# Moving a softmax subtraction and a normalisation of a small attention layer from VectorE to GpSimd

## What was changed

From job 2 of layer a on, VectorE takes the greatest score and signals a new semaphore; GpSimd subtracts it in place, at slots 24 and 29 of its own order, ahead of the products with the values of tiles 0 and 1. The multiplication by the reciprocals of the sums is made by GpSimd at slot 40. VectorE no longer waits for its own maximum there, so it has two links of its chain fewer for each job. ScalarE's and TensorE's orders, the waits of their instructions and the product buffers are unchanged.

```diff
+            def a_subtract(m, g):
+                pool.wait_ge(a_max_ready, m * 2 + (g + 1 - A_AHEAD * 2))
+                rows = slice(g * 2 * AH, (g + 1) * 2 * AH)
+                nc.gpsimd.tensor_tensor(a_s[:, rows, :], a_s[:, rows, :],
+                                        a_max[:, rows].rearrange("p (h o) -> p h o", o=1)
+                                        .to_broadcast([P, 2 * AH, AH]), ALU.subtract).then_inc(a_s_ready, 1)
+
+            def a_normalise(m):
+                pool.wait_ge(a_prod_used, pool_products(m) + (2 * NT + 2))
+                pool.wait_ge(a_rec_ready, m + 1)
+                o = s_o[:, :, :].rearrange("p t (h d) -> p (t h) d", d=AD)
+                nc.gpsimd.tensor_tensor(o, o, a_rec[:, :].rearrange("p (h o) -> p h o", o=1)
+                                        .to_broadcast([P, NT * AH, AD]), ALU.mult).then_inc(s_o_ready, 1)
...
                     for t in range(NT):
                         if e == G_SCORES[t]:
                             a_scores_step(m, t)
+                    for g in range(2):
+                        if e == A_SOFTMAX[g]:
+                            a_subtract(m, g)
                     for t in range(NT):
                         if e == G_VALUES[t]:
                             a_values_step(m, t)
+                    if e == A_NORMALISE:
+                        a_normalise(m)
...
                 rows = slice(g * 2 * AH, (g + 1) * 2 * AH)
+                if top is a_max:
+                    nc.vector.reduce_max(top[:, rows], a_s[:, rows, :], AX.X).then_inc(a_max_ready, 1)
+                    return
                 links.link(nc.vector.reduce_max(top[:, rows], a_s[:, rows, :], AX.X))
...
-                    if e == A_NORMALISE:
-                        a_normalise(m)
```

More of the change, by code:

```diff
@@ L221, in bass_hybrid_attention_ffn_kernel @@
         a_own_summed = sem("a_own_summed")
+        a_max_ready = sem("a_max_ready")
         a_s_ready = sem("a_s_ready")
@@ L888, in bass_hybrid_attention_ffn_kernel @@
         F_LINKS = 5
-        A_LINKS = 4
+        A_LINKS = 2
+        START_A_LINKS = 4
         REST_LINKS = len(REST_SOFTMAX)
-        START_LINKS = 2 * A_LINKS - REST_LINKS + len(OWN_SCORES) + len(OWN_VALUES)
-        A_HEAD_LINKS = 2 + sum(e < UNITS for e in A_SOFTMAX)
+        START_LINKS = 2 * START_A_LINKS - REST_LINKS + len(OWN_SCORES) + len(OWN_VALUES)
+        A_HEAD_LINKS = 2
         B_LINKS = 9
```

## The program it belongs to

```python
# layer a, after a layer norm; h = t = 16 heads, d = 8
scores = einsum('bshd,bstd->bsht', Q, K) / sqrt(8)
attn   = softmax(scores, axis=-1)
out    = einsum('bsht,bstd->bshd', attn, V).reshape(b, s, 128)
a(x)   = out @ Wfc.T
# ffn: attention over 512 rows in 8 heads of 64, the best 3 of 8 heads kept by a gate
x = x + a(ln(x));  x = x + ffn(ln(x));  x = x + b(ln(x));  x = x + ffn(ln(x))
```

## Where the time went without the edit

| what | before |
|---|---|
| median time (lowest to highest) | 1212.85 us (1212.69 to 1212.91) |
| the profiled execution: its time, its span | 1212.49 us, 1210.7 us |
| busy share of the span: PE, DVE, ACT, POOL | 92%, 71%, 70%, 37% |
| chain that ended last, share by engine | PE 70%, DVE 18%, issue 5%, ACT 4%, POOL 1% |
| busy in 300 to 370 us (layer a beside the ffn): PE, DVE, ACT, POOL | 65.46, 57.80, 50.25, 43.72 us of 70 |
| busy in 650 to 720 us (layer b beside the ffn): PE, DVE, ACT, POOL | 69.58, 44.34, 52.73, 11.52 us of 70 |
| granted TensorE clock in both stretches | 1.00 |

### Profiler output for the unedited kernel

One profiled execution on the slowest core, in us unless ns is written; L12 is line 12 of the kernel. 1 busy time (PEld: TensorE's weight loads), 2 busy tenths in 40 slices (PEclk: granted clock), 3 DMA queues, 4 the chain that ended last, 5 costly groups with the idle time before them and its releaser, 6 DMA issues.

```text
span 1210.7 us, 21089 instructions
## 1 busy us (share of the span) xinstructions
PE 1112.8 (92%) x6568; PEld 783.7 (65%) x6568; DVE 856.8 (71%) x1663; ACT 848.5 (70%) x2002; POOL 445.4 (37%) x280
## 2 busy tenths in 40 slices
PE   3258999898999989899999999999999999999998
PEld 1145567575766757566776777677677767767675
DVE  7898886969779696986656666665666657565543
ACT  4056776767678677767868786886868688686774
POOL 7754955838386593840212112021211202121100
PEclk8579999999999999999999999999999999999999
DMA  4013232233233133233323332332343233234340
GB/s 122 0 44 82 49 88 69 62 87 80 57 80 84 46 87 87 52 79 87 74 58 87 87 72 58 95 82 56 87 95 81 51 93 87 54 85 96 88 96 10
DMA packets 56597, 88.85 MB, mean 73 GB/s; under 512 B 8552, under 2 KB 15216, under 8 KB 56560
## 3 DMA queue, kind: packets, MB, share of 16 engines
q1 hardware_dynamic: 56560, 88.38, 31.0%
HBM read 3.68 MB, written 2.10 MB: 5 GB/s over the span
## 4 chain that ended last, share of the span: by engine, by line
PE 70%; DVE 18%; issue 5%; ACT 4%; POOL 1%; DVEq 0%; DMA 0%; ACTq 0%; POOLq 0%
PE heads_out L1441 15%; PE turned L1426 14%; PE scores L1418 8%; PE scores L1419 7%; PE side L1454 4%; DVE neg_max L1008 4%; DVE a_s L1060 4%; PE misc L1369 3%; PE misc L1371 3%; PE misc L1370 3%; PE side L1477 3%; DVE s_o L1094 3%; ACT probs L764 2%; PE misc L1396 1%; PE side L1465 1%
## 5 line engine op out<-in xcount | busy, mean ns | idle before, releaser
L1008 DVE TENSOR_REDUCE neg_max<-scores 128x1 f32<-128x512 f32 x512 | 343.8, 680 | 139.3 <-PE scores L1419 139.2
L764 ACT ACTIVATE probs<-scores,neg_max 128x512 f32<-128x512 f32 x512 | 356.4, 696 | 69.5 <-DVE neg_max L1008 68.1
L770 ACT ACTIVATE probs_t<-turned 128x512 f32<-128x512 f32 x512 | 308.3, 602 | 93.3 <-PE turned L1426 90.9
L1426 PE MATMUL turned<-ident,probs 128*128 128x128 f32 x2048 | 312.6, 275 | 23.6 <-ACT probs L764 22.3
L1426 PEld LDWEIGHTS turned<-ident,probs 128*128 128x128 f32 x2048 | 247.9, 141 | 93.7 <-ACT probs L764 45.9
L624 POOL TENSOR_TENSOR scale_w<-gate,recip 128x512 f32<-128x512 f32 x63 | 65.9, 1046 | 543.5 <-DVE recip L1013 426.4
L1418 PE MATMUL scores<-k_lo,q_rows 128*128 128x512 f32 x512 | 259.1, 506 | 6.0 <-DVE k_lo L975 5.1
L1441 PE MATMUL heads_out<-probs_t,v_sb 128*64 128x512 f32 x1008 | 230.2, 598 | 0.0
L1419 PE MATMUL scores<-k_twice,q_rows 128*128 128x512 f32 x512 | 203.5, 398 | 0.0
L1441 PEld LDWEIGHTS heads_out<-probs_t,v_sb 128*64 128x64 f32 x1008 | 66.8, 136 | 117.8 <-issue 116.0
L1418 PEld LDWEIGHTS scores<-k_lo,q_rows 128*128 128x128 f32 x512 | 97.8, 191 | 68.5 <-issue 55.4
(11 more groups left out here) (194 smaller groups left out, 1524.7 us busy)
## 6 DMA issues: line engine op xcount, KB each, us to landing
q_rows<-q_hi SPq DMA_DIRECT2D x126, 256.0 KB, 3.7
k_twice<-k_hi SPq DMA_DIRECT2D x252, 128.0 KB, 2.8
q_rows<-q_lo SPq DMA_DIRECT2D x126, 128.0 KB, 3.7
out_dram<-x_all SPq DMA_DIRECT2D x7, 256.0 KB, 2.5
x_all<-in_L_attn_a_x_dram SPq DMA_DIRECT2D x2, 256.0 KB, 3.2
probs_t<-in_L_ffn_Wkv_dram SPq DMA_DIRECT2D x1, 512.0 KB
probs_t<-in_L_ffn_Wq_dram SPq DMA_DIRECT2D x1, 256.0 KB
wo<-in_L_ffn_Wo_dram SPq DMA_DIRECT2D x1, 256.0 KB
```

Of the source, the lines that this page charges most:

```text
L764: nc.scalar.activation(probs[:, u % 4, :], scores[u % 3][:, :], ACT.Exp, bias=neg_max[:, u:u + 1], accum_out=row_sum[:, u:u + 1]).then_inc ...
L770: nc.scalar.activation(probs_t[:, h % 4, :, t * P:(t + 1) * P], turned[u % 2][:, :].rearrange("p (c q) -> p c q", c=NT), ACT.Copy)\
L1008: nc.vector.tensor_reduce(neg_max[:, u:u + 1], scores[u % 3][:, :], AX.X, ALU.max, negate=True)\
L1426: last = nc.tensor.transpose(tile_of(turned[u % 2], c), probs[:, u % 4, c * P:(c + 1) * P], ident[:, :])
```

## Expected

TensorE sets the pace but idles for exponentials that VectorE makes late. About 2.3 us a job off VectorE, less 1.4 to 1.6, leaves about 0.7, times six jobs 4 us: 1208.8 us, range 1203.5 to 1216.

## On the chip

The edit cost 0.69% of the run time.

The kernel with the change takes 1220.80 us (1220.60 to 1221.08), beside 1212.77 us of the kernel before on the same chip. The ratio is 1.0069, with a 95% interval of 1.0052 to 1.0087: it is slower by 8.0 us.

What follows compares the result with a forecast made beforehand.

Steps and rivals of the forecast that it cites:

- Time taken off VectorE can shorten the period, up to TensorE's idle time before its transposes: Periods with layer a: VectorE runs almost without a gap for some 35 us; relieving it gains up to 2.6 us a period.
- The late subtractions eat 1.4 to 1.6 us of a job's gain: Layer a jobs: subtractions behind GpSimd's product delay exponentials and the second value product, costing 1.4 to 1.6 us a job.
- The multiplication frees 0.6 us: Layer a jobs: on GpSimd the multiplication delivers at about the same moment and frees 0.6 us a job.
- The way to the other side: Late subtraction stops ScalarE 1.4 us beyond VectorE's gain, TensorE waits, a job loses 0.8 us: 1217.7 us; chance of slower 0.25.

## Afterwards

### Why the prediction was wrong

The prediction was 1208.8 us, a gain of 4 us; measured were 1220.8 us, a loss of 8.0 us, outside its range of 1203.5 to 1216 us.

**The main cause was not in the sum, and this is the step that failed.** The prediction counted what late subtractions do to ScalarE and TensorE, and put at nothing what GpSimd's longer order does to VectorE's other instructions. On GpSimd the two subtractions of a job take 1.07 us each and stand behind products of 4.6 us. In the period that begins at 344 us of the span (348 us after the change), GpSimd took 23.06 us from the end of the half sum that frees its buffer to the end of its third product of attention weights and values, where it had taken 21.64 us; that product ended 5.0 us later in the span, while VectorE was only 3.9 us behind when it came to the ffn's gate, the step that picks 3 of 8 heads. There a tiny addition on VectorE (`g_den`), which the change does not touch, stands still until the running product ends: 0.44 to 0.59 us a period before, 1.29 to 1.75 us after, 5.9 us more over the six periods.

That this wait makes the loss was shown by taking it away: with the gate's addition given to ScalarE and one operand of its comparisons read from PSUM, the changed kernel took 1212.61 us, even with the kernel before (ratio 0.9999, 0.9990 to 1.0008). Its granted clock, 0.969 to 0.973, was about that of the changed kernel (0.971), so the clock does not explain the 8 us. Part of the 1212.61 us is the wait that the kernel before had as well: with the addition made as a sum over pairs, which does not wait, it took 1210.80 us. Like against like, the change costs some 1.3 us (by the two ratios, 0.9999 and 0.9988) to 1.8 us (1212.61 less 1210.80), an estimate from two runs that were not made side by side, and the longer wait in the gate about 6 of the 8.0 us.

The periods point to the end of the product, and not to the length of the wait, as what sets the pace. In the kernel after, the three periods with a granted clock of 0.98 had the shorter waits (1.29 to 1.33 us) and the three with 1.00 the longer ones (1.74 to 1.75 us), and the periods were about as long: 73.3 to 73.6 and 73.1 to 73.4 us.

The rule of the wait, as far as the traces show it: the addition of a constant with operand and result in SBUF, and the comparison with two operands in SBUF, wait for the end of GpSimd's running instruction; a sum over pairs that does the same addition (0.21 us) and the comparison with one operand in PSUM (0.42 us) do not. The Trainium skill has such a rule in "SBUF — State Buffer", section "Who interferes with whom": VectorE has a pair of ports of its own and shares a second pair with GpSimd, "Whoever issues first gets the shared pair for the whole instruction; the other **fully blocks**"; it names `tensor_scalar`, the operation of this addition, among those that can take the pair, and says that an instruction with two SBUF inputs contends with a GpSimd instruction that reads SBUF. By that rule a sum and a comparison that reads PSUM would pass freely. The traces agree in each of these four forms.

**"Time taken off VectorE can shorten the period, up to TensorE's idle time before its transposes" (2.6 us a period): borne out in part.** In the same period the first subtraction's absence brought VectorE 0.96 us forward, but the period as a whole grew. The change gained time only with the gate kept clear and the two exponentials of layer a one unit later in ScalarE's order: 1208.78 us against 1212.55 us of the kernel before, 3.8 us. TensorE's idle time before its transposes did not shrink even there (16.6 us between 160 and 560 us, 14.6 us before), so that this idle time is the bound is not shown.

**"The late subtractions eat 1.4 to 1.6 us of a job's gain": the mechanism was right, the sum incomplete.** The first subtraction began 8.45 us later in the span than before, 4.9 us later than its own period, where the prediction had 4 us: it left out that a 128x512 multiplication for the ffn's scale (1.03 us) stands in GpSimd's queue ahead of the fourth product. ScalarE then waited 23.1 us before ten exponentials instead of 3.0 us. VectorE gained 0.96 us at the first subtraction and should have gained some 0.75 us at the second. It lost 0.41 us at the fourth product, a wait that the prediction did not have, and behind the second maximum, where it waits for scores, it lost 0.83 us net. So 2.0 us (0.41 + 0.83 + 0.75) were eaten. The last two terms, 1.6 us, agree with the estimate, in part by luck, since the first delay was longer than predicted. That this wait works through ScalarE's order was shown by moving the two exponentials one unit later, with the gate kept clear: the kernel took 1208.78 us instead of 1212.61 us, and VectorE's wait for scores there fell from 2.09 to 0.37 us.

**"The multiplication frees 0.6 us" a job: wrong.** With the multiplication alone on GpSimd the kernel took 1212.43 us, the kernel before 1212.29 us (ratio 1.0002, 0.9993 to 1.0012). Soon behind it VectorE needs a tile of the ffn's queries from ScalarE (`q_hi`), and its wait for that rose from 7.3 to 11.0 us between 160 and 560 us: the six times 0.6 us became waiting. The prediction took the whole stretch for bound by VectorE up to its last instruction.

**The way to the other side** was named as the late subtractions stopping ScalarE, and TensorE with it, with 1217.7 us. That is nearer to the measured time, but not by its mechanism: those waits were there in full, 23.1 us, when the gate was kept clear of GpSimd, and the kernel then took 1212.61 us, no more than the kernel before.

### What to carry to other kernels

Before work goes to GpSimd, look for the short instructions on VectorE that meet GpSimd's long ones: compare one instruction's duration in a stretch where GpSimd runs with a stretch where it is idle (here 0.57 against 0.17 us), for such a wait counts as busy time and no list of waits shows it. Freeing one of them may not be enough: with the gate's addition alone rewritten the wait went on to the comparison behind it (1.29 us), and the kernel still took 1216.35 us. An instruction put at the end of a queue of long ones delivers late by what stands ahead of it; move its consumer in the other engine's order in the same change (here the exponentials, one unit later). And a gain at the end of a stretch is none if the next instruction waits for another engine.

### What the runs showed of the hardware

- The gate's addition on VectorE, an instruction of 0.17 us, took up to 3.02 us: it was held by a GpSimd instruction that had begun before it, and ended 0.03 to 0.05 us after that one each time.
- The block goes both ways. With all products counted, GpSimd's took 4671 ns on average before and 4559 to 4565 ns after, when VectorE no longer subtracted between them; one that began 0.3 us after a subtraction on VectorE took 5.03 us. In the kernel before, VectorE's subtraction took 0.75 to 1.00 us with both operands in SBUF, and 0.69 us in the first two jobs, which keep the greatest scores in PSUM; one of those four, at 84.86 us, ran while a product did (83.71 to 88.22 us).
- VectorE's busy time fell by only 6.8 us (856.8 to 850.0 us), though 14.2 us of subtractions and multiplications left it (12 of 0.84 us and 6 of 0.68 us); the 5.9 us of longer waiting in the gate's addition (`g_den`) count as busy, and the other 1.5 us were not followed up.
- The mean granted TensorE clock was 0.971 after and 0.976 before: stretches of 72 to 74 us with layer a show 0.98 in three cases out of six after and in one before, all others 1.00. Runs of the kernel before with 0.975 or 0.976 took 1211.1 to 1212.2 us, and those with 0.968 to 0.970 took 1212.6 to 1213.5 us, so a difference of this size goes with some 1.6 us (medians), not with 8.
